# A graph layer with layer norm: two more columns multiplied together, and 86 split chunks

## What was changed

Columns 12 and 13 are now taken together as 14 and 15 are, and `MERGED` names both pairs by their first column. Row 13's chunks of columns 12 to 15 are kept from step 11, and its degree is finished after the last product of step 11 (it was after product 13 of step 12). Steps 10 and 11 split 8 chunks each and no longer 9, and three cells are given up at product 8 of step 9 and no longer at product 11 of step 10.

```diff
-RETIRE_AT = (10, 11)
+RETIRE_AT = (9, 8)
...
-SPLITS = {5: 4, 6: 3, 7: 5, 8: 6, 9: 8, 10: 9, 11: 9, 12: 8, 13: 14, 14: 14, 15: 8}
+SPLITS = {5: 4, 6: 3, 7: 5, 8: 6, 9: 8, 10: 8, 11: 8, 12: 8, 13: 14, 14: 14, 15: 8}
...
+MERGED = (12, BOTH)
+def first_of(k):
+    return k - 1 if k - 1 in MERGED else k
+def fold_of(k):
+    return k + 1 if k in MERGED else k
...
 def kept(r):
-    return range(min(r, BOTH), min(S, r + NEAR[r] + 1))
+    return range(first_of(r), min(S, r + NEAR[r] + 1))
...
-PRODUCTS = [(k, pos) for k in range(BOTH) for pos in range(S)]
-PRODUCTS += [(k, pos) for k in (BOTH, LAST) for pos in range(OPENING)]
-PRODUCTS += [(k, pos) for pos in range(OPENING, S) for k in (BOTH, LAST)]
+PRODUCTS = []
+for step in range(S):
+    if step in MERGED:
+        PRODUCTS += [(k, pos) for k in (step, step + 1) for pos in range(OPENING)]
+        PRODUCTS += [(k, pos) for pos in range(OPENING, S) for k in (step, step + 1)]
+    elif first_of(step) == step:
+        PRODUCTS += [(step, pos) for pos in range(S)]
...
 def prepared_in(r):
-    return min(r, BOTH) - 1
+    return first_of(r) - 1
...
     if kind == "xs":
-        return S * (a - 1) + (S // 2 if a < LAST else -0.5)
+        return S * (a - 1) + (S // 2 if first_of(a) == a else -0.5)
...
-FOLDS = [(k, pos) for k, pos in PRODUCTS if not is_resident(k, pos) and k != BOTH]
+FOLDS = [(k, pos) for k, pos in PRODUCTS if not is_resident(k, pos) and k not in MERGED]
...
-PREPARE_AFTER = {(r - 1, PREPARE_AT): r for r in range(1, LAST)}
-PREPARE_AFTER[BOTH - 1, S - 1] = LAST
+PREPARE_AFTER = {(prepared_in(r), PREPARE_AT if first_of(r) == r else S - 1): r for r in range(1, S)}
...
-                rank = 16.0 * a + b + 1.5
+                rank = PRODUCT_AT[a, b] + 1.5
...
-                    fold = ("fold", LAST if k == BOTH else k, pos)
-                    if k != LAST:
+                    fold = ("fold", fold_of(k), pos)
+                    if first_of(k) == k:
                         wait_bank(*fold)
                     target = prod[:, BANK_USE[fold] % ROTATING, :]
-                    begin, end = k != LAST, k != BOTH
+                    begin, end = first_of(k) == k, k not in MERGED
```

More of the change, by code:

```diff
@@ L50 @@
 BOTH = S - 2
+MERGED = (12, BOTH)
[3 more added lines that the diff above has]
+    return k + 1 if k in MERGED else k
 def kept(r):
-    return range(min(r, BOTH), min(S, r + NEAR[r] + 1))
+    return range(first_of(r), min(S, r + NEAR[r] + 1))
 def before(k):
-    return k - 1 if k < LAST else BOTH - 1
+    return first_of(k) - 1
 def rows_of(k):
+    k = first_of(k)
     there = [i for i in range(S - 1, -1, -1) if k in kept(i)]
@@ L133, in due @@
         r = PIECES[a][0]
-        return S * (r - 1) + PIECE_DUE - PIECE_STEP * (FAR_BEFORE[r + 1] - a)
+        return S * prepared_in(r) + PIECE_DUE - PIECE_STEP * (FAR_BEFORE[r + 1] - a)
     if kind == "xs":
-        return S * (a - 1) + (S // 2 if a < LAST else -0.5)
+        return S * (a - 1) + (S // 2 if first_of(a) == a else -0.5)
     if kind == "x":
@@ L204 @@
 HALF_AT = half_places()
-FOLDS = [(k, pos) for k, pos in PRODUCTS if not is_resident(k, pos) and k != BOTH]
+FOLDS = [(k, pos) for k, pos in PRODUCTS if not is_resident(k, pos) and k not in MERGED]
 FOLD_AT = {fold: n for n, fold in enumerate(FOLDS)}
 BANK_USES = [("parts", 0)]
-PREPARE_AFTER = {(r - 1, PREPARE_AT): r for r in range(1, LAST)}
-PREPARE_AFTER[BOTH - 1, S - 1] = LAST
+PREPARE_AFTER = {(prepared_in(r), PREPARE_AT if first_of(r) == r else S - 1): r for r in range(1, S)}
 for step, at in PRODUCTS:
-    if not is_resident(step, at) and step != LAST:
-        BANK_USES.append(("fold", LAST if step == BOTH else step, at))
+    if not is_resident(step, at) and first_of(step) == step:
+        BANK_USES.append(("fold", fold_of(step), at))
     if (step, at) in PREPARE_AFTER:
@@ L267, in plan @@
         task(("far", z), "ACT", together * (0.40 + 0.45 * blocks), [("piece", z)] + after,
-             16.0 * (r - 1) + 11.0 * n / len(FAR[r]), 0.1)
+             16.0 * prepared_in(r) + 11.0 * n / len(FAR[r]), 0.1)
     def bank_free(*use):
@@ L280, in prepare @@
         task(("power", r), "POOL", 1.5, [("degree", r)])
-        two_before = [("half", BOTH - 1, S - 1, H - 1) if is_split(BOTH - 1, S - 1) else ("chunk", BOTH - 1, S - 1)]
+        two_before = ("half", r - 2, S - 1, H - 1) if is_split(r - 2, S - 1) else ("chunk", r - 2, S - 1)
         task(("scale", r), "ACT", 1.9 if r in SPLIT_AT else 1.3, [("power", r), ("xs", r)] +
-             (two_before if r == LAST else []), -1000.0 + r, 0.2)
+             ([two_before] if r >= 2 else []), -1000.0 + r, 0.2)
     def turn(p):
@@ L293, in plan @@
         begin = [load, ("scale", k)]
-        if not is_resident(k, pos) and k != LAST:
-            begin += bank_free("fold", LAST if k == BOTH else k, pos)
+        if not is_resident(k, pos) and first_of(k) == k:
+            begin += bank_free("fold", fold_of(k), pos)
         at = float(PRODUCT_AT[k, pos])
@@ L320, in plan @@
                                                     else []), 0, 0.0)
-        if not is_resident(k, pos) and k != BOTH:
+        if not is_resident(k, pos) and k not in MERGED:
             staged = [("turn", pos - 2)] if k == LAST and pos >= 2 else []
```

## The computation

```python
# x (8192, 128), adj (8192, 8192), weight (128, 128), all float32
degree = jnp.sum(adj, axis=1)
d_is = degree ** (-0.5)
normalized_adj = d_is[:, None] * adj * d_is[None, :]
out = normalized_adj @ (x @ weight)
return layernorm(x + out, axis=-1)          # eps 1e-5
```

## Baseline

| what | value |
|---|---|
| time, median of 3 runs | 967.18 us (966.95 to 968.32) |
| profiled execution: its own time, its span | 971.39 us, 969.6 us |
| TensorE busy | 870.4 us, 90% of the span |
| VectorE busy | 778.0 us, 80% |
| ScalarE busy | 396.6 us, 41% |
| read from memory | 363.92 MB, 380 GB/s over the span |
| VectorE, first adds of a sum (line 826) | 178 of 1221 ns |
| VectorE, second adds of a sum (line 834) | 162 of 693 ns |
| VectorE, low part of a split half (line 870) | 130 and 46 of 1219 and 1218 ns |
| VectorE, folds into the accumulator (line 855) | 130 of 688 ns |

### Its profile

The page is one execution under the profiler, slowest core; times in us unless marked ns, Lnnn a source line. Parts: engine busy times, 40 slices in busy tenths (PEclk is TensorE's granted clock), DMA queues, the critical chain, the costliest instruction groups (busy, mean ns, idle before and its releaser), DMA issues. The chain is left out here.

```text
span 969.6 us, 8697 instructions
## 1 busy us (share of the span) xinstructions
PE 870.4 (90%) x2656; PEld 486.5 (50%) x2656; DVE 778.0 (80%) x1108; ACT 396.6 (41%) x554; POOL 53.8 (6%) x38
## 2 busy tenths in 40 slices
PE   0087897898898999999999999999999999999996
PEld 0033343343343344555545565656565667766764
DVE  4757478678777887989798899999989888888874
ACT  2231432332423213351525344736465344475742
POOL 0000000000000000000000000000000000112121
PEclk9999998999999999999999999999999999999998
DMA  9999999999999999999999999989999988499941
GB/s 372 422 422 422 421 420 422 420 421 420 411 398 422 421 408 422 417 421 421 420 417 387 422 408 422 382 362 361 407 403 398 366 336 315 189 372 373 353 166 43
DMA packets 54189, 368.68 MB, mean 380 GB/s; under 512 B 6016, under 2 KB 6144, under 8 KB 10240
## 3 DMA queue, kind: packets, MB, share of 16 engines
q1 hardware_dynamic: 54144, 368.14, 93.7%
HBM read 363.92 MB, written 4.19 MB: 380 GB/s over the span
## 5 line engine op out<-in xcount | busy, mean ns | idle before, releaser
L752 PE MATMUL prod<-cell,scaled 128*128 128x512 f32 x824 | 374.5, 605 | 21.1 <-DMA cell<-adj_t 14.1
L647 ACT ACTIVATE cell<-cell 128x2048 f32<-128x2048 f32 (+2 forms) x116 | 156.3, 1348 | 315.3 <-DMA cell<-adj_far 315.3
L752 PEld LDWEIGHTS prod<-cell,scaled 128*128 128x128 f32 x824 | 158.9, 194 | 216.0 <-issue 194.1
L826 DVE TENSOR_TENSOR pair_sum<-cell 128x1024 f32<-128x1024 f32 x178 | 217.4, 1221 | 55.9 <-DMA cell<-adj_t 52.0
L752 PE MATMUL resident<-cell,scaled 128*128 128x512 f32 x520 | 237.2, 602 | 18.8 <-DMA cell<-adj_t 18.5
L669 ACT ACTIVATE hi<-cell 128x1024 fp32r<-128x1024 f32 x130 | 132.2, 1054 | 142.7 <-DMA cell<-adj_t 65.2
L752 PEld LDWEIGHTS resident<-cell,scaled 128*128 128x128 f32 x520 | 98.1, 192 | 137.2 <-issue 107.2
L870 DVE TENSOR_TENSOR cell_lo<-cell,hi 128x1024 fp32r<-128x1024 f32 x130 | 155.4, 1219 | 6.1 <-ACT hi L669 6.1
L834 DVE TENSOR_TENSOR quad_sum<-pair_sum 128x512 f32<-128x512 f32 x162 | 112.2, 693 | 16.6
L855 DVE TENSOR_TENSOR out_acc<-prod,out_acc 128x512 f32<-128x512 f32 x130 | 89.0, 688 | 41.7 <-PE prod L752 26.9
L770 PE MATMUL prod<-cell_lo,s_hi 128*128 128x512 f32 x228 | 89.9, 394 | 0.0
(11 more groups left out here) (48 smaller groups left out, 561.3 us busy)
## 6 DMA issues: line engine op xcount, KB each, us to landing
cell<-adj_t SPq DMA_DIRECT2D x261, 1024.0 KB, 10.6
cell<-adj_far SPq DMA_DIRECT2D x78, 1024.0 KB, 11.6
xs<-x_k SPq DMA_DIRECT2D x16, 256.0 KB, 8.2
cell<-x_n SPq DMA_DIRECT2D x4, 1024.0 KB, 8.7
out<-cell SPq DMA_DIRECT2D x16, 256.0 KB, 2.7
w_sb<-weight SPq DMA_DIRECT2D x1, 64.0 KB, 1.9
```

What stands on the lines that cost most here:

```text
L647: nc.scalar.activation(part, part, ACT.Copy, accum_out=far_parts[:, first_b + n, group:group + 1])\
L752: ins = nc.tensor.matmul(target, scaled[:, k % 2, b, :], chunk[:, b, :], start=begin and b == 0, stop=end and b == B - 1)
L826: nc.vector.tensor_tensor(pair_sum[:, :, :], chunk[:, 0:2, :], chunk[:, 2:4, :], ALU.add).then_inc(pair_done, 1)
```

## Forecast, written ahead of the run

TensorE was taken to set the time from about 550 us until the last two columns. Its terms, +1.3 -0.5, about +0.8 us, and about 1 us for late work gave 969.0 us, with a range of 965.6 to 974.0.

## On the chip

The edit hardly moved the run time (+0.33%).

The changed kernel takes 970.44 us (969.62 to 971.24, 6 runs) against 966.98 us for the kernel before, timed beside it: a ratio of 1.0033, with a 95% interval of 1.0023 to 1.0043, or about 3.2 us (2.2 to 4.2). Timed once more among the experiments it was 1.0023 (1.0014 to 1.0033). So it is slower by 2.2 to 3.2 us.

A forecast was written before the change was run, and what follows sets the result against it.

The forecast's parts named there:

- the three outcomes that it gave a chance: Whole kernel: faster by over 0.2%, chance 0.15; within 0.2%, 0.47; slower by over 0.2%, 0.38.
- Two chunks that become plain: Steps 10 and 11, one chunk each: plain costs TensorE 0.6 to 0.7 us more than split, 1.3 together.
- The ten folds that fall away: VectorE: ten folds at 688 ns, 6.9 us, are spared off the path, so this does not shorten it.
- The wait of 0.54 us for a fold: TensorE's one wait for a fold, at 806.62 us in step 13, may go: -0.5 us.
- Late sums, splits or loads: Steps 10 and 11, VectorE nearly full: each late one costs TensorE one to five us; about 1 us added.
- Three cells given up earlier, four loads earlier, the late load of row 13's x: Loads shift where DMA engines are full; a late load costs TensorE one to five us, within the about 1 us.
- The way to the other side: VectorE's relief in steps 12 and 13 lets the last two columns lose waits; the kernel ends at 965 us.

## Review

### Why the prediction was right or wrong

The prediction was 969.0 us, about 1.8 us slower than the 967.18 us it started from, with a range of 965.6 to 974.0; measured were 970.44 us, 3.2 us slower by the ratio in the first timing and 2.2 us in a second. The direction and the ground for it (TensorE sets the time there, VectorE's relief is off the path, TensorE gets more work) were right. The size was short, and of the three outcomes that it gave a chance the likeliest, within 0.2% (0.47), did not come.

The main cause of the slower time is one late low part on VectorE, 1.74 us; the two plain chunks, 1.3 us, come next. Merging two columns puts off each fold until both products of a row block are done. VectorE runs its instructions in the order fixed at build time; it stood 3.03 us for the last fold of columns 12 and 13, and the sum and the low part of the next chunk stood behind it. TensorE then waited 1.74 us, at 829 us. With that one fold moved behind the low part, and nothing else changed, the wait was gone, columns 12 and 13 took 2.0 us less (103.80 for 105.81), and the kernel was 1.0009 of the kernel before (0.9997 to 1.0020) in place of 1.0033 and 1.0023. With that chunk left plain, another way to the same end, it was 1.0015 (1.0004 to 1.0026). The wait belongs to the order and not to the merging as such: two other merged kernels took 103.80 us for these columns, and a kernel with the splits reduced and no merging took 105.79, for another wait.

Point by point:

- *Two chunks that become plain cost 1.3 us.* Right. Steps 10 and 11 took 50.55 and 50.54 us in place of 49.89 each, and the same in a kernel with only this edit, which ran at 1.0016 of before (1.0003 to 1.0029), though 1.1 us of its loss lies in columns 12 and 13, where TensorE waited 1.52 us for the scaled rows. The Trainium skill, "FP8 and Floating Point Precision", section "TensorE Precision Notes", gives a true float32 product four passes. The traces come near it: a plain block took 0.86 us (3.43 by four), which is 3.7 of the products of 0.23 us of which a split block has three (0.69, or 2.76 by four).
- *The ten folds that fall away (6.9 us of VectorE) are off the path.* Right: VectorE went from 43.8 to 35.9 us of busy time in the window 742 to 790, and TensorE, which had no gap there, gained nothing. Columns 12 and 13 without any wait took 103.80 us merged and 103.97 us unmerged.
- *The wait of 0.54 us for a fold may go.* Right, it went. The term is as small as was said.
- *Late sums, splits or loads: about 1 us, looked for in steps 10 and 11, where four more sums less two splits (10.4 - 4.9 us) were to fill VectorE.* This is the step that failed, in its place and its size; that an allowance for something late stood in the sum at all, and a late low part came elsewhere, is in part luck. In the changed kernel VectorE did not run fuller in steps 10 and 11 than before (45.6 and 45.2 of 50 us in the windows 640 to 690 and 690 to 740, against 45.1 and 44.8), and TensorE waited for nothing there. The sums did come (29.7 us of pair and second adds between 645 and 746 us for 25.2), but low parts made room for them: 37.0 us for 45.5, of which the two dropped splits are 4.9 and the rest came later, from 746 to 798 us, where low parts grew from 23.4 to 32.4 us. The wait came at the end of columns 12 and 13 and cost 1.74 us, and 2.0 with the restart. It was a fold's place in a fixed order: VectorE had been busy without a gap for 21 us and then stood for 3.03. The shortage in step 11 is real, but the two dropped splits and the early cells together paid for it (which of the two no run separates): with the merging alone and all 88 splits VectorE was busy 47.9 of 50 us in most of step 11, and the step took 2.55 us more. That kernel ran at 1.0035 of before (1.0023 to 1.0047), part of which can be its lower granted clock (0.985 against 0.988).
- *Three cells given up earlier, four loads earlier, the late load of row 13's x.* No cost was found. The cells and the splits without the merging ran at 1.0006 (0.9994 to 1.0019). The load queue did stand for the scaling of row 12, 13.6 us up to 743.4 us, and the DMA share in the window 694 to 742 fell from 0.99 to 0.83; TensorE had loads enough and did not wait.
- *The way to the other side: the last two columns lose waits.* In part it came true. TensorE's waits from 850 us on fell from 5.2 to 3.8 us (4.3 in a second trace), and the stage from 115.35 to 114.07 us (114.59). It gave back part of the loss and not more. The prediction had this as a way to another outcome and had nothing for it in its sum.

The stages in the traces add up to 1.2 us more than before in one trace of the changed kernel, 1.7 in the other: 1.3 for the plain chunks, 1.15 for columns 12 and 13, less 0.8 to 1.3 in the last two. That is close to the 1.8 us of the forecast, but by terms that it did not have: one larger wait, and a gain that takes much of it back. The times say 2.2 and 3.2 us. What makes the remaining microsecond is open. Part of it is the draw of the traces: the changed kernel's profiled execution was the fastest of its six runs, 0.8 us under their median, and the one before, less the 3.4 us that its half clock cost, lies 1.0 us over its median. The clock does not explain it: in the second timing the mean granted clock was 0.988 for the changed kernel and 0.987 for the kernel before.

### What to carry to other kernels

When a change puts off the end of some work (here a fold that now follows two products), look in the fixed order of every engine for what stands behind it: a wait on an engine with plenty of free time can hold up work that another engine needs. The busy share of a window did not show it: VectorE was relieved from 742 to 790 us, and the late instruction came in the window behind, where it was busy for 41.2 of 48 us. The row to look for is an idle time of the "free" engine shortly before a wait of the busy one. It can be any engine: with only the splits reduced, ScalarE stood 2.89 us for a load, the scaling of the rows stood behind it, and TensorE waited 1.52 us. And when fewer instructions fall away on an engine that does not set the time, count the gain as nothing, and what is paid for it (two plain chunks) in full.

### What the runs showed of the hardware

- Single stretches at half clock (1.2 in place of 2.4 GHz), 3.41 us long, come late in a kernel in some executions only: behind 250 us the profiled kernel before had two (at 499.5 and 926.2), the one with only the merging had one (at 877.7), the other six traces none before the last turn. Each began 0.5 to 1.2 us after the end of a wait of TensorE of 1.8 to 2.0 us; but the changed kernel's waits of 1.77 and 1.68 us at 499 us, and one of 1.98 us at 925.7 with the splits alone, had none behind them. One costs 1.7 us when TensorE is the limit, as much as the whole effect looked for. Spans of single traces are not to be compared without it; distances between shared marks are.
- Apart from that, stages in which TensorE never waits repeat to the hundredth: steps 10 and 11 took 50.54 or 50.55 us in six traces of five kernels with 8 splits a step. The wait of 1.74 us was the same in two executions as well. Such a wait costs its stage a little more than its length: with one of 1.74 us columns 12 and 13 took 105.81 us in place of 103.80, and with one of 1.52 us 105.79 in place of 103.97.
